# Second layer: the ELU moved from VectorE to ScalarE and GpSimd

## The edit

VectorE loses its four ELU operations. ScalarE forms max(-y, 0) and max(y, 0) out of PSUM and exp of the first negated; GpSimd adds the two, adds the heads, and adds K(x - 1), which it forms in place of x - 1; ScalarE multiplies by 1/K. TensorE's next transposes into aux wait for ScalarE's second Relu in place of VectorE's sum.

```diff
--- before.py
+++ after.py
@@ -210,9 +210,9 @@
         KB = K * BLK
 
         vown = room(v0_flat, 7 * KB, TPB, K, VW)
-        ymin = room(v0_flat, 3 * KB, TPB, K, D)
+        yneg = room(v0_flat, 3 * KB, TPB, K, D)
         yexp = room(v0_flat, 4 * KB, TPB, K, D)
-        elu = room(v0_flat, 5 * KB, TPB, K, D)
+        ypos = room(v0_flat, 5 * KB, TPB, K, D)
         ob = room(v0_flat, 6 * KB, TPB, D)
         esum = room(v0_flat, 6 * KB + TPB * D, TPB, D)
 
@@ -277,7 +277,8 @@
         att_done = sem("att_done")
         fs6_done, fs2_done = sem("fs6_done"), sem("fs2_done")
         ln1_done, attT_psum, attT_done = sem("ln1_done"), sem("attT_psum"), sem("attT_done")
-        y_mm, ymin_done, yexp_done, elu_done = sem("y_mm"), sem("ymin_done"), sem("yexp_done"), sem("elu_done")
+        y_mm, yneg_done, yexp_done, ypos_done = sem("y_mm"), sem("yneg_done"), sem("yexp_done"), sem("ypos_done")
+        elu_done = sem("elu_done")
         last_var, last_rstd, last_norm = sem("last_var"), sem("last_rstd"), sem("last_norm")
         xm_done, esum_done = sem("xm_done"), sem("esum_done")
         ob_done, out_stored = sem("ob_done"), sem("out_stored")
@@ -503,6 +504,14 @@
                     pool.tensor_tensor(vown[:, :, k, :], kh[k][:, :, 0:VW], kh[k][:, :, HL:HL + VW],
                                        ALU.add).then_inc(vown_done, 1)
 
+            def elu_sum(n):
+
+                pool.wait_ge(ypos_done, n)
+                pool.wait_ge(yexp_done, n)
+                link(pool.tensor_tensor(yexp, yexp, ypos, ALU.add), elu_done, 2 * n - 1)
+                link(pool.tensor_tensor(esum, yexp[:, :, 0, :], yexp[:, :, 1, :], ALU.add), elu_done, 2 * n)
+                link(pool.tensor_tensor(esum, esum, xb[:], ALU.add), esum_done, n)
+
             def epilogue1(n, blk):
 
                 steps = [0]
@@ -526,8 +535,8 @@
                 chain(pool.tensor_tensor(ta, ta, bc(es2[:, :, 0], KT), ALU.subtract))
                 pool.tensor_tensor(tb, ta, bc(erstd[:], KT), ALU.mult).then_inc(ln1_done, 1)
                 wait_here(pool, x1_back, n * 16)
-                pool.tensor_scalar(xb[:], xb[:], -1.0, None, ALU.add).then_inc(xm_done, 1)
-                wait_here(pool, ob_done, n)
+                link(pool.tensor_scalar(xb[:], xb[:], float(K), -float(K), ALU.mult, ALU.add), xm_done, n)
+                elu_sum(n)
                 assert steps[0] == EP1
 
             def last1(n, blk):
@@ -718,12 +728,20 @@
                 scaled_values(c, (0, 1))
                 high_values(c)
 
+            y = aux[:, :, :].rearrange("p b n -> p (b n)")
+            flat = "p t k d -> p (t k d)"
+
             def ep1(n):
                 act.wait_ge(attT_psum, n)
                 for k in range(K):
                     normalised(lnT[:, k, :], aux[:, k, :], 2).then_inc(attT_done, 1)
-                act.wait_ge(ymin_done, n)
-                act.activation(yexp, ymin, ACT.Exp).then_inc(yexp_done, 1)
+                act.wait_ge(y_mm, n)
+                act.activation(yneg.rearrange(flat), y, ACT.Relu, scale=-1.0).then_inc(yneg_done, 1)
+                act.activation(ypos.rearrange(flat), y, ACT.Relu).then_inc(ypos_done, 1)
+                act.wait_ge(yneg_done, n)
+                act.activation(yexp, yneg, ACT.Exp, scale=-1.0).then_inc(yexp_done, 1)
+                act.wait_ge(esum_done, n)
+                act.activation(ob, esum, ACT.Copy, scale=1.0 / K).then_inc(ob_done, 1)
                 act.wait_ge(ob_done, n)
                 act.dma_start(out_t[:, ds((n - 1) * TPB, TPB), :], ob).then_inc(out_stored, 16)
                 wait_here(act, out_stored, n * 16)
@@ -969,25 +987,6 @@
                 dve.wait_ge(att_done, n * K)
                 stats(ta, KT, es6, es2, fs6_done, fs2_done, n * KT)
 
-            y = aux[:, :, :].rearrange("p b n -> p (b n)")
-            flat = "p t k d -> p (t k d)"
-
-            def elu_min(n):
-                dve.wait_ge(y_mm, n)
-                dve.tensor_scalar(ymin.rearrange(flat), y, 0.0, None, ALU.min).then_inc(ymin_done, 1)
-
-            def elu_sum(n):
-
-                dve.wait_ge(yexp_done, n)
-                dve.scalar_tensor_tensor(out=elu.rearrange(flat), in0=y, scalar=0.0, in1=yexp.rearrange(flat),
-                                         op0=ALU.max, op1=ALU.add).then_inc(elu_done, 1)
-                dve.wait_ge(elu_done, n)
-                dve.tensor_tensor(esum, elu[:, :, 0, :], elu[:, :, 1, :], ALU.add).then_inc(esum_done, 1)
-                dve.wait_ge(esum_done, n)
-                dve.wait_ge(xm_done, n)
-                dve.scalar_tensor_tensor(out=ob, in0=esum, scalar=1.0 / K, in1=xb[:], op0=ALU.mult,
-                                         op1=ALU.add).then_inc(ob_done, 1)
-
             low_values1(0)
             dve.wait_ge(w_in, 16)
             turn1(0, 0)
@@ -1005,17 +1004,11 @@
                         turn1(b, q)
                     if i == 0:
                         stats_att(b)
-                    elif i == 3:
-                        elu_min(b)
-                    elif i == 4:
-                        elu_sum(b)
             own_keys1(NB)
             dve.wait_ge(h1_back, NB * 16)
             add_scaled(ta, KT, hb).then_inc(att_done, K)
             stats_att(NB)
             normalise(tb, ta, KT, 3).then_inc(ln1_done, 1)
-            elu_min(NB)
-            elu_sum(NB)
 
 
         @block.tensor
@@ -1158,7 +1151,7 @@
             def ep1_T(n):
                 pe.wait_ge(ln1_done, n)
                 if isinstance(n, int):
-                    pe.wait_ge(elu_done, n - 1)
+                    pe.wait_ge(ypos_done, n - 1)
                 for k in range(K):
                     for t in range(TPB):
                         ins = pe.transpose(aux[:, k, t * P:(t + 1) * P], tb[:, k * TPB + t, :], ident[:])
```

## The program it belongs to

```python
atten = jax.nn.softmax(e, axis=1)
att = atten @ h + x
att = _ln(att, g2, b2)
h_next = h_next + jax.nn.elu(att @ ff1_w[i].T) / K
...
x = x + L1   # residual
```

## The kernel as it stood

| | |
|---|---|
| median of 3 runs | 3595.21 us (3594.55 to 3595.65) |
| profiled execution: time, span | 3598.01 us, 3596.4 us |
| busy share PE, DVE, ACT, POOL | 89%, 91%, 44%, 20% |
| DVE ELU minimum, L977, 128x1024 out of PSUM | x16, 1216 ns |
| DVE ELU maximum and sum, L982, 128x1024 out of PSUM | x16, 1212 ns |
| DVE sum of heads L985 and last step L988, 128x512 | x16 each, 692 ns |
| ACT Exp, L726, 128x1024 | x16, 1061 ns |
| ACT out of PSUM, L638, 128x512 | x32, 773 ns |
| POOL L517, 128x1024, second layer | x15, 1893 ns |
| POOL L445, 128x512, first layer | x15, 1030 ns |
| matmuls L1116: idle before them for VectorE's p_sb | 195.2 us in all |

### Profiler output for the unedited kernel

One profiled execution on the slowest core, in us unless ns is written; L12 is line 12 of the kernel. 1 busy time (PEld: TensorE's weight loads), 2 busy tenths in 40 slices (PEclk: granted clock), 3 DMA queues, 4 the chain that ended last, 5 costly groups with the idle time before them and its releaser, 6 DMA issues.

```text
span 3596.4 us, 113494 instructions
## 1 busy us (share of the span) xinstructions
PE 3208.2 (89%) x44812; PEld 2774.4 (77%) x44812; DVE 3287.9 (91%) x4553; ACT 1577.1 (44%) x2159; POOL 703.9 (20%) x585
## 2 busy tenths in 40 slices
PE   3999999999999999999968988899988888888887
PEld 3777777777777777777758888888888888888887
DVE  5999888998889898889979999999999999999997
ACT  6887887877878778778763000000000000000000
POOL 6022201222112222112200212211212211112220
PEclk7999999999999999999989999999999999999998
DMA  3666666666666666666631111111111111111111
GB/s 80 213 206 196 205 198 198 203 197 197 200 199 199 198 198 204 194 198 204 203 94 53 51 43 57 52 57 58 51 48 52 58 57 52 56 44 57 57 46 36
DMA packets 202009, 446.88 MB, mean 124 GB/s; under 512 B 11552, under 2 KB 28576, under 8 KB 201632
## 3 DMA queue, kind: packets, MB, share of 16 engines
q1 hardware_dynamic: 164400, 341.15, 31.3%
q10 hardware_dynamic: 30688, 78.65, 5.9%
q0 software_dynamic: 6544, 21.01, 2.3%
HBM read 361.01 MB, written 79.76 MB: 123 GB/s over the span
## 4 chain that ended last, share of the span: by engine, by line
PE 50%; DVE 30%; issue 15%; ACT 2%; POOL 1%; DVEq 1%; DMA 0%; SPq 0%; ACTq 0%; POOLq 0%
DVE p_sb L950 17%; PE acc L1116 17%; PE acc L1098 14%; PE acc L1086 13%; PE maskT L1074 4%; DVE p_sb L804 3%; DVE p_sb L821 2%; DVE e_sb L813 2%; DVE es L763 1%; DVE oc L962 1%; PE aux L1155 1%; PE aux L1172 1%; ACT e_sb L629 1%; DVE es L766 1%; DVE v_raw L982 1%
## 5 line engine op out<-in xcount | busy, mean ns | idle before, releaser
L1116 PE MATMUL acc<-v,p_sb 128*128 128x129 f16 (+1 forms) x24576 | 1465.0, 221 | 210.5 <-DVE p_sb L950 195.2
L1116 PEld LDWEIGHTS acc<-v,p_sb 128*128 128x128 f16 x24576 | 1434.2, 98 | 239.3 <-DVE p_sb L950 209.5
L950 DVE SCALAR_TENSOR_TENSOR p_sb<-v_raw,xT,m_sb 128x512 f32<-128x512 uint8 (+2 forms) x2048 | 1509.9, 809 | 54.0 <-PE acc L1116 52.5
L1098 PEld LDWEIGHTS acc<-v_raw,p_sb 128*128 128x128 f16 x12288 | 787.8, 98 | 313.0 <-issue 67.2
L1098 PE MATMUL acc<-v_raw,p_sb 128*128 128x129 f16 (+1 forms) x12288 | 881.0, 220 | 48.9 <-DVE p_sb L804 42.6
L629 ACT ACTIVATE e_sb<-acc,beta_n,beta_s 128x512 f32<-128x512 f32 x1024 | 801.9, 785 | 248.5 <-PE acc L1086 247.1
L1086 PE MATMUL acc<-xT 128*128 (+1 forms) x3072 | 835.9, 381 | 1.2 <-ACT e_sb L629 1.2
L813 DVE TENSOR_TENSOR e_sb<-e_sb,m_sb 128x1024 f32<-128x1024 f32 x512 | 650.9, 1271 | 180.2 <-ACT e_sb L629 171.4
L804 DVE TENSOR_TENSOR p_sb<-e_sb,p_sb 128x1024 f16<-128x1024 f32 x512 | 657.6, 1284 | 0.0
L625 ACT CAST m_sb<-maskT 128x1024 uint8<-128x1024 bf16 (+1 forms) x512 | 518.5, 1013 | 63.5 <-PE maskT L1074 29.4
L1074 PE MATMUL maskT<-ident_b,adj_sb 128*128 128x128 bf16 x4096 | 397.2, 220 | 34.9 <-issue 34.9
(11 more groups left out here) (148 smaller groups left out, 1270.1 us busy)
## 6 DMA issues: line engine op xcount, KB each, us to landing
adj_sb<-in_adj_dram SPq DMA_DIRECT2D x256, 1024.0 KB, 5.4
mask_scratch<-m_sb ACTq DMA_DIRECT2D x128, 512.0 KB, 3.0
m_sb<-mask_scratch SPq DMA_DIRECT2D x128, 512.0 KB, 3.3
v_raw<-w_scratch ACTq DMA_DIRECT2D x14, 512.0 KB, 4.9
v<-in_x_dram SPq DMA_DIRECT2D x8, 512.0 KB, 3.6
xb<-in_x_dram POOLq DMA_DIRECT2D x16, 256.0 KB, 5.7
x_scratch<-xb POOLq DMA_DIRECT2D x16, 256.0 KB, 4.3
h_scratch<-hb POOLq DMA_DIRECT2D x16, 256.0 KB, 2.8
```

Source lines behind the costliest of these rows:

```text
L950: ins = dve.scalar_tensor_tensor(out=p_sb[:, u % PRING, k, :], in0=v0_flat[:, ds((b % 2) * KB + k * BLK, BLK)], scalar=cpk[:, k, ds(jt, 1) ...
L1098: ins = pe.matmul(acc0(t), weights[:, wh, t * P:(t + 1) * P], v0[:, ds((q * UNR + u) * (2 * VP) + vh * VP, VW)], start=(first and t % 2 == ...
L1116: ins = pe.matmul(acc1(k, t), p_w[:, u % PRING, k, t * P:(t + 1) * P, wh], v1_16[:, ds(jt * (2 * HW) + (2 * k + vh) * HL, VW)], start=(fir ...
```

## Expected

VectorE and TensorE were taken as nearly level in the second layer, about 1.33 and 1.39 us a weight tile. 3595.2 - 9.5 + 10.5 + 3.3 = 3599.5, put at 3598 us since GpSimd's stretch may be partly hidden; range 3588 to 3606.

## Timing with the edit

The edit cost 0.60% of the run time.

| | before | after |
|---|---|---|
| median | 3594.88 us (4 runs, 3591.5 to 3595.65) | 3616.09 us (4 runs, 3612.95 to 3618.21) |
| ratio | | 1.0060, 95% interval 1.0043 to 1.0078: slower |
| profiled execution: time, span | 3598.01, 3596.4 us | 3612.95, 3611.1 us |
| DVE busy in all | 3287.9 us | 3288.4 us |
| POOL busy in all | 703.9 us | 773.4 us |

VectorE was relieved of about 16 x 3.8 = 61 us of ELU, and its busy time did not fall. The page's row for the weights (busy, mean ns, idle before and its releaser) says where it went: the weights are the same operations on the same data and take 56.7 us longer.

What follows compares the result with a forecast made beforehand.

Steps and rivals of the forecast that it cites:

- removing VectorE's ELU is worth 15 x 0.63 us, not 15 x 3.8: Second layer, 15 blocks: TensorE waits only 0.63 us for weights after VectorE's 3.8 us ELU; gain at most 9.5 us.
- VectorE loses about 0.65 us per us of GpSimd's arithmetic: VectorE's weight half-tiles beside busy GpSimd: median 1.75 us instead of 0.74, roughly 0.65 us lost per us.
- cost VectorE some 3.5 us ... where the slack is about 2.6 to 2.9 us: a stall near 0.7 us, which gives back the 0.63: Each block, just after the ring is full: GpSimd's three added additions, about 5.3 us, stall by about the 0.63 us gained.
- +1 us over 15 blocks: Net of the 15 blocks: 9.5 us gained from removed VectorE work against 10.5 us lost to GpSimd's additions.
- The last block: 3.3 us forecast: Last block, nothing to hide behind: first ELU operation to store grows from 5.06 to about 8.4 us, 3.3 us more.

## Looking back

### Why the prediction was wrong

**The time.** 3598 us was forecast, within 3588 to 3606, most likely no measurable change; 3616.09 us was measured, 0.6% slower (0.43% to 0.78%), and 0.61% (0.47% to 0.75%) when it was repeated.

**The main cause.** GpSimd's three additions of the ELU stretch the weight operations that VectorE makes at the same time. In each of 15 blocks 5.9 us of additions cost VectorE 4.1 us in one stretch, more than the 3.8 us of ELU work that it was relieved of, which had been spread over two places. VectorE's lead over TensorE is then four tiles, all that the ring of weight tiles holds, and it does not last: TensorE waits 1.47 us for weights, where it had waited 0.63. With ScalarE's part kept and the three additions moved back to VectorE, the wait was gone and the kernel took 0.24% less than before; with the additions left out, 0.40% less; with the wide one made twice, 1.55% more than before, and the wait was 3.34 us where the granted clock held. So relieving VectorE of its passes over PSUM is a gain, and GpSimd's part turns it into a loss.

**Right: removing VectorE's ELU is worth 15 x 0.63 us, not 15 x 3.8.** The ring hides the rest. With the additions left out of the kernel altogether, VectorE only fell back to TensorE's pace of 1.38 us a tile. The quickest blocks take 105.0 us there, 105.0 with the additions on VectorE, and 105.7 before; the gain of 0.7 a block is the 0.63 and a little. One such block of the kernel with the additions on VectorE and one with them left out (columns: stretch, its length, busy us and instructions of PE, PEld, DVE, ACT and POOL, granted clock, DMA share, GB/s):

```profile
2359.00:2464.00 105.00, 92.44 (x1563) 90.77 (x1561) 102.05 (x158) 6.37 (x11) 18.83 (x14) 1.00 0.17 54
2359.40:2464.40 105.00, 92.42 (x1564) 90.83 (x1562) 100.10 (x155) 6.38 (x12) 18.27 (x13) 1.00 0.17 55
```

**Right: VectorE loses about 0.65 us per us of GpSimd's arithmetic.** 4.1 of 5.9 is 0.69. The finer reading is that one weight operation is held up by each addition: 2854, 1758 and 1750 ns, where 744 is usual, beside additions of 2.68, 1.61 and 1.59 us. The additions give way too: each is about 0.35 us longer than in the last block, where VectorE makes no weights (2.34, 1.26 and 1.26 us), which is about the time for which the weight operation begun before it still ran. The Trainium skill, "SBUF — State Buffer", section "Who interferes with whom", says that a VectorE instruction with two inputs in SBUF contends with a GpSimd instruction that reads SBUF, and calls the port pair that the two share an exclusive lock. The weight operations read a row of factors and a mask from SBUF. By that rule a weight operation stands still for what is left of the addition that it meets: 2.3, 1.2 and 1.2 us here, which with its own 0.74 would give 3.05, 1.96 and 1.95 us, and the trace agrees within some 0.2 us. The same section says that only that shared pair causes contention, so none with ScalarE: its three passes took 1.02 to 1.06 us each, and with the additions on VectorE the weight operations beside them kept 734 to 754 ns.

**The step that failed: "cost VectorE some 3.5 us ... where the slack is about 2.6 to 2.9 us: a stall near 0.7 us, which gives back the 0.63".** The mechanism held and its size did not. The wide addition was priced at 1.9 us, from an operation of GpSimd of the same size whose second input is broadcast; with two full inputs it took 2.68 us. (That the broadcast makes the difference is not shown; two other operations of that size with a broadcast input took 2.14 and 2.22 us in the kernel before.) The additions came to 5.9 instead of 5.3 us, VectorE's loss to 4.1 instead of 3.5, and the slack, what the ring of four tiles hides, was at the low end, 4.1 - 1.5 = 2.6. A wait is the difference of two nearly equal terms: an error of 0.6 us in one and 0.2 in the other doubled it, and 15 blocks made about 12 us of that. The term of "+1 us over 15 blocks", the stall less the 0.63 us of before, was 15 x 0.84 = 12.6 us.

**The last block: 3.3 us forecast, 3.7 seen** (8.77 against 5.06 us from the first ELU operation to the store). ScalarE's passes over PSUM took 1.02 us instead of 1.25, GpSimd's additions 2.34+1.26+1.26 instead of 1.9+1.05+1.05. With the new ELU in the last block alone the kernel took 1.0009 (0.9995 to 1.0022) of the time before.

**What stays open.** 12.6 + 3.7 = 16.3 us is 0.45%, just above the lower end of the first interval and just below that of the second; some 5 to 7 us are not accounted for by these two terms. The profiled executions differ by 14.7 us in their spans, about what the two terms give. That of the kernel before lies 3.1 us above its median and that of the kernel after 3.1 us below, so the missing time shows in neither of the two traces, and the forecast had no term for it. Executions of one kernel differ by how many blocks contain a drop of TensorE's granted clock from 2.4 to 1.2 GHz. Two blocks of the kernel before (columns as above):

```profile
2070.00:2177.20 107.20, 95.32 (x1564) 93.38 (x1562) 102.88 (x159) 3.91 (x8) 19.79 (x14) 0.97 0.16 53
2714.80:2820.50 105.70, 92.52 (x1563) 90.76 (x1561) 102.78 (x159) 3.90 (x8) 19.78 (x14) 1.00 0.17 54
```

and two of the kernel after:

```profile
2177.80:2286.20 108.40, 95.41 (x1565) 93.46 (x1563) 103.21 (x155) 6.36 (x11) 24.15 (x16) 0.97 0.18 53
2286.20:2392.80 106.60, 92.56 (x1563) 90.80 (x1561) 103.11 (x155) 6.36 (x11) 24.13 (x16) 1.00 0.18 54
```

At the full clock a block takes 0.9 us more after than before, which is the wait; at 0.97, in either kernel, 1.4 to 2.0 us more than at the full clock. Of the 13 middle blocks 8 had a drop in the profile of before, but only 1 when the same blocks were profiled with just the last block's ELU changed; 7 and 6 had one in the two profiles of the changed kernel, and all 13 with the wide addition made twice. Drops of one execution alone can so be worth 12 us. Behind a longer wait for weights there are drops of another kind: with the wide addition made twice TensorE waited 2.55 us behind GpSimd's additions, and in 10 of 15 blocks its granted clock fell right behind that wait, to 0.56 over the next 3 us in one of them. Behind the 1.47 us of the changed kernel it stayed at 1.00 in all 15 blocks of both profiles; its drops lie behind the outer loop's wait, as before. Whether a typical execution of it has more of those, and so the missing 5 to 7 us, is not shown.

### What to carry to other kernels

GpSimd is not a free place for elementwise work while VectorE runs operations like these weights, with two inputs in SBUF. In these runs each addition cost VectorE the addition's own length beside it, less about 0.6 us. Where a ring (a few buffers that let the producer run ahead) hides a delay, count the delay against the slack at that moment: VectorE's own 2.6 us of additions cost nothing, and what GpSimd's additions took beyond the slack was paid nearly in full in every block. Price an operation from a row with the same kinds of operands in the same surroundings, since with a broadcast input the same size took 1.89 to 2.22 us here and not 2.68; and move off the critical engine only what another engine can do without slowing it, as ScalarE did here.

### What the runs showed of the hardware

- At every turn of the outer loop TensorE stands for about 3 us, whatever VectorE does. In the kernel before, this wait is 2.65 to 3.17 us and the profile puts it to VectorE; with the additions moved back to VectorE, and VectorE well ahead, it is still there, 3.25 us in one block, and is called "issue". The trace records one branch instruction of TensorE there, 3.35 us long at 2714.77 before and 3.81 us at 2715.84 after, where the inner loops' branches take 0.07 us. So a releaser named by the profile need not be the cause. The Trainium skill, "Runtime: NRT & Kernel Launch", section "Instruction fetch mechanics", says that a taken branch whose target is outside the two pages of instructions at hand must fetch the target's page before execution goes on. The long branch fits, and no run here took the loop apart.
- An addition of GpSimd was itself longer beside VectorE's weights: 2.68, 1.61 and 1.59 us in a block, 2.34, 1.26 and 1.26 in the last block with VectorE idle.
- In the blocks with a drop, the granted clock of TensorE fell right behind the outer loop's wait. In this block of the kernel before it was 0.86 on average over the 12 us from there, and 0.50, the level of 1.2 GHz, for 3.4 us of them (columns as above).

```profile
2070.00:2082.00 12.00, 8.84 (x127) 8.40 (x125) 9.19 (x14) 1.21 (x4) 0.00 (x0) 0.86 0.25 84
2074.80:2078.20 3.40, 3.11 (x30) 2.84 (x27) 1.67 (x3) 0.25 (x1) 0.00 (x0) 0.50 0.32 124
```
